# Two seams of a two-layer transformer block: an expert, a query and a value projection in other places

## The chip, the cores and the metric

The kernel runs on one core of one Trainium2 chip. The metric is the device time of one execution in microseconds; times are given as the median of several runs. A granted clock of 1.00 in the profile is TensorE at 2.4 GHz, 0.50 is 1.2 GHz.

## What is computed

The input x is 2 batches of 512 tokens of 128 values, with a context of 2 batches of 154 tokens of 96 values. Four sub-layers are added to x in turn, each on a layer-normalised x:

```python
x = x + cross_attention_0(layernorm(x), ctx)   # 16 heads of 64, masked keys
x = x + moe_0(layernorm(x))                    # 8 experts, top 2, plus a shared expert
x = x + cross_attention_1(layernorm(x), ctx)   # 8 heads of 64
x = x + block_1(layernorm(x))                  # self attention, 16 heads of 8, then 8 experts, top 2
```

Of moe_0, each expert's output is `silu(x @ up_e + b_e) @ down_e`, weighted by a gate weight per token (zero for all but two experts) and summed; the shared expert is added to every token. All of it is in float32, but for the self attention's scores, whose operands are split into bf16 parts.

## The kernel before, in words

Nothing is scheduled by a compiler here: each engine has its own program, written out by hand, and the engines meet at semaphores. PE (TensorE) runs the matmuls and transposes, ACT (ScalarE) the exponentials and half of the copies out of PSUM, DVE (VectorE) maxima, divisions, sums and the other half, POOL (GpSimd) small statistics, SP (SyncE) only issues DMAs. Each engine takes its instructions strictly in the order written.

**Banks.** PSUM is handed out in rings. `claim(ring, key)` on PE takes the next bank of a ring and, if that bank was in use, waits until its last reader has released it. Ring S is the two double banks S0, S1; T is T0, T1; K is T0, T1, C0, C1; W is T0, T1, C1; A is C0. The rings share banks, so a claim in T may have to wait for a reader of a bank that was claimed through W or K. `filled(engine, key)` waits for PE's result, `freed(key)` is the release, `taken(engine, key)` waits for that release.

**The first layer's experts, batch 1** (`ffn0`). PE issues `expert(1, e)` for e = 0 to 7: four groups of 128 tokens, in ring K (L577). DVE follows with `expert(1, e)`, four instructions `x += y * weight` (L1429). The shared expert and the bias rows are one more K bank, `shared(1)` (L587, L591), which DVE adds with `downs(0, 1, ...)` (L1452). Among these the next sub-layer is begun: queries of batch 0 (L394, ring K), and the first two tiles of its scores (`scores(xa[1], 0)` and `(…, 1)`, L409, ring S). Before, PE's order after expert 5 is: scores 0, queries 2 and 3, shared, scores 1, expert 6, expert 7. DVE's is: expert 5, maxima 0, query 3, shared sum, maxima 1, divide 0, expert 6; expert 7 follows inside the first step of the cross attention.

**The second cross attention** (`cross1`, `step`). It has 16 tiles t: batch, then block of 128 queries, then group of 4 heads. Step t on PE issues scores of tile t+2 (L409), turns the probabilities of tile t (L418, ring T; it waits for DVE's division L1251), and multiplies tile t-1 with the values (L441); every second step turns and multiplies the keys past 128 as well (L428, L451). DVE's step t is maxima of t+2 (L1240), divide t+1 (L1249, L1251), sums of a finished row (L1264), copies of the rests (L1256). ACT's is the copy of tile t (L932) and the exponentials of t+2 (L923). Batch 1's four queries (L394, ring T) are put one behind each of the steps 3 to 6; ACT copies queries 0 and 2 (L888), DVE queries 1 and 3 (L1199). The scores of tile 9, which step 7 issues, read queries 2 and 3.

**The self attention** (`self_attention`). A unit u is one batch and 4 heads; there are 8. Scores are needed twice: `score_pair` (L724, ring S, two matmuls) feeds DVE's row maxima (`pair_maxima`, L1504), which go by POOL, PE, ACT and a DMA into the operands of unit u; then the transposed scores (`sst`, L792, ring W, with a claim for each of four heads in each of four key blocks kt) go through ACT's exponentials (L1103) into the value matmuls (L737). The pairs run ahead of the units: 11 pairs before unit 0, then in unit 0 four in kt = 0 (two behind its second `sst`, two at its end) and three in each kt after that. In unit 0, `warm("W", 4)` issues four matmuls of no use at the end of each kt, ahead of the pairs there. `value_rows(b)` (PE L707, ACT L904) projects the values of a batch, in ring T; those of batch 1 are needed by unit 4. `rounding(1, 1)` (ACT L899) and `third_parts(1)` (DVE L1217) split batch 1's queries and keys, which SP stores and loads again in another order (L1730, L1742).

Counted through the program, 84 claims of ring T come ahead of that of batch 1's `value_rows`, so its bank is T0, and 12 of ring W ahead of unit 0, so the four `sst` of kt = 0 take T0, T1, C1, T0 and those of kt = 1 T1, C1, T0, T1. The edit changes neither count: the queries are the same four claims.

Of the kernel before, what the change touches and what calls it, by code (L numbers as in the profile page):

```python
# [43 lines left out]
def build(nc, t, out):  # L44
# [9 lines left out]
    E = t["L0_ffn_up_w"].shape[0]  # L54
# [11 lines left out]
    with ctx:  # L66
# [234 lines left out]
        def _(pe):  # L301
# [214 lines left out]
            def cross1():  # L516
                a = xa[1]
                for t in range(len(a.tiles)):
                    step(a, t)
                    if t == 2:  # L520
                        xt(2, 1, "T")
                    if 3 <= t < 7:
                        query(a, 1, t - 3)
                last_step(a)
                value_rows(0)

# [101 lines left out]
            def ffn0():  # L628
                up0(0, 2)
                context_rows(xa[1], "k", range(0, 2), "K")  # L630
                up0(0, 3)
                context_rows(xa[1], "k", range(2, 4), "K")
                context_rows(xa[1], "v", range(0, 2), "K")
                up0(0, 4)
                context_rows(xa[1], "v", range(2, 4), "K")
                folded_values(xa[1], 0, 0)
                xt(1, 1, "K")
                folded_values(xa[1], 0, 1)
                gate(0, 1, "K")
                up0(1, 0)  # L640
                up0(1, 1)
                expert(0, 0)
                expert(0, 1)
                bias_rows(0)
                for k in range(2, E // 2 + 1):
                    up0(1, k)
                    expert(0, 2 * k - 2)
                    expert(0, 2 * k - 1)
                shared(0)
                folded_values(xa[1], 1, 0)  # L650
                for e in range(E):
                    expert(1, e)
                    if e == 1:
                        bias_rows(1)
                    if e == 2:
                        folded_values(xa[1], 1, 1)
                    if e == 3:
                        xt(2, 0, "S")
                    if e == 4:
                        query(xa[1], 0, 0, "S")  # L660
                        query(xa[1], 0, 1, "S")
                    if e == 5:
                        scores(xa[1], 0)
                        query(xa[1], 0, 2, "K")
                        query(xa[1], 0, 3, "K")
                        shared(1)
                        scores(xa[1], 1)

# [59 lines left out]
            def self_attention():  # L728
# [50 lines left out]
                warm("W", 3)  # L779
                queries_keys(1)  # L780
                score_pair()
                value_rows(1)
                for u in range(len(uu)):
                    b, g = uu[u]
                    if g == 0:
                        taken(pe, ("vs", b))
                    pe.wait_ge(mrow_ready, 16 * 4 * (u + 1))
                    for kt in range(QT):
                        for j in range(G4):
                            c, r = (G4 * g + j) // 2, slice(64 * (j % 2), 64 * (j % 2) + TERMS + 2)  # L790
                            ps = claim("W", ("sst", u, kt, j))
                            mm(ps[:, :], stackk[b][r, c, kt * P:(kt + 1) * P], stackq[b][r, c, :],  # L792
                               start=True, stop=True).then_inc(full(("sst", u, kt, j)), 1)
                            if j == 1:
                                for _ in range(PAIRS[u][kt][0]):
                                    score_pair()
                            if j % 2 and kt == 0 and u:
                                values(u - 1, QT - 1, j // 2)
                            if j == 1 and (u, kt) in UPS and kt == 0:
                                up1_half(*UPS[u, kt])  # L800
                            if j == 1 and kt == 1:
                                claim("A", ("spv", u))
                                values(u, 0, 0)
                            if j == 3 and kt == 1:
                                if u:
                                    back(u - 1)
                                values(u, 0, 1)
                            if j % 2 and kt >= 2:
                                values(u, kt - 1, j // 2)
                            if j == 1 and (u, kt) in UPS and kt:  # L810
                                up1_half(*UPS[u, kt])
                        if kt == 1 and u + 1 < len(uu):
                            maxima(u + 1)
                        if u and g == 0 and kt == 2:
                            row_outT(b - 1)
                        if u and g == 0 and kt == 3:
                            row_project(b - 1)
                        if u == 0:
                            warm("W", 4)
                        for _ in range(PAIRS[u][kt][1]):  # L820
                            score_pair()
                        ffn1_first(u, kt)
# [28 lines left out]
        def _(act):  # L851
# [220 lines left out]
            def self_attention():  # L1072
                uu, G = units, HS // G4

                def maxima(u):
                    ps = filled(act, ("smT", u))
                    if u >= 2:
                        act.wait_ge(mrow_ready, 16 * 4 * (u - 1))
                    cp(mT[:, u % 2, :], ps[0:8, 0:256].bitcast(BF16)).then_inc(freed(("smT", u)), 1)

                def back(u):
                    ps = filled(act, ("spv", u))
                    cp(OS[:, u % 2, :], ps[:, :]).then_inc(freed(("spv", u)), 1)  # L1083

                def row_outT(b):
                    ps = filled(act, ("onT", b))
                    cp(OT[:, b, :], ps[:, :]).then_inc(freed(("onT", b)), 1)

                maxima(0)
                xt(3, 1)  # L1090
                rounding(1, 0)
                value_rows(1)
                for u in range(len(uu)):
                    b, g = uu[u]
                    for kt in range(QT):
                        if u:
                            if kt < QT - 1:
                                act.wait_ge(p_used, 3 * (u - 1) + kt + 1)
                            else:
                                filled(act, ("spv", u - 1))  # L1100
                        for j in range(G4):
                            ps = filled(act, ("sst", u, kt, j))
                            A.activation(PT[:, 4 * kt + j, :], ps[:, :], ACT.Exp, scale=SSCALE)\  # L1103
                                .then_inc(freed(("sst", u, kt, j)), 1)
                            if j == 1 and (u, kt) in UPS:
                                up1_half(*UPS[u, kt])
                        if kt == 0 and u:
                            back(u - 1)
                        if u == 0 and kt == 0:
                            rounding(1, 1)  # L1110
                        if kt == 1 and u + 1 < len(uu):
                            maxima(u + 1)
                        if u and g == 0 and kt == 2:
                            row_outT(b - 1)
                        ffn1_first(u, kt)
                back(len(uu) - 1)
                row_outT(B - 1)
# [23 lines left out]
        def _(dve):  # L1141
# [187 lines left out]
            def cross1():  # L1329
                a = xa[1]  # L1330
                for t in range(len(a.tiles)):
                    if t == 12:
                        remainders(0)
                    step(a, t)
                    if t == 0:
                        expert(1, E - 1)
                        taken(dve, ("dx", 1, E - 1))
                        statistics(2, 1)
                    if t == 1:
                        normalise(2, 1)  # L1340
                    if 3 <= t < 7 and t % 2 == 0:
                        query(a, 1, t - 3)
                    if t == 9:
                        normalise(3, 0)
                    if t == 13:
                        third_parts(0)
# [107 lines left out]
            def ffn0():  # L1454
# [11 lines left out]
                taken(dve, ("dn", 0, 0))  # L1466
                statistics(2, 0)
                for e in range(E - 1):
                    expert(1, e, ("dn", 0, 1) if e == 6 else None)
                    if e == 1:  # L1470
                        normalise(2, 0)
                    if e == 5:
                        maxima(xa[1], 0)
                        query(xa[1], 0, 3)
                        downs(0, 1, ("dx", 1, 5))
                        maxima(xa[1], 1)
                        divide(xa[1], 0)

            def ffn1_first(u, kt):
                u -= len(units) - 2  # L1480
# [316 lines left out]
```

## Time and profile before

| | us |
|---|---|
| median of 3 runs | 383.66 |
| lowest, highest | 381.51, 384.52 |
| profiled execution, its time | 383.85 |
| profiled execution, its span | 382.1 |
| PE busy | 353.6 (93%) |
| DVE busy | 274.9 (72%) |
| ACT busy | 241.6 (63%) |
| POOL busy | 52.4 (14%) |

The span runs from the first to the last instruction of the trace; the 1.75 us between it and the execution's time lie around it. "Busy" counts waiting for nothing, but for PE it also counts the `warm` matmuls. Matmuls overlap, and the profile models their ends, so that the distance from one start to the next says more than a duration. The mean granted clock of TensorE is 0.989.

### The profile page before, as it was taken

How to read it: one execution, taken by the hardware profiler on the slowest of the kernel's cores; microseconds unless marked ns; L12 is line 12 of the kernel's file. 1: busy time of each engine (PE TensorE's matmuls, PEld its weight loads, DVE VectorE, ACT ScalarE, POOL GpSimd, SP SyncE). 2: the span in 40 equal slices, each digit the busy share in tenths (PEclk: the TensorE clock that was granted, in tenths of full speed). 3: DMA queues.
4: the chain of work that ended last, by engine and by line, in shares of the span. 5: the costliest groups of instructions: out<-in, count | busy, mean ns of one | idle time of the engine just before them, and what ended most of it. 6: DMA issues, size and time to landing. Idle time of an engine off the chain costs nothing.

```text
span 382.1 us, 7619 instructions
## 1 busy us (share of the span) xinstructions
PE 353.6 (93%) x2737; PEld 223.3 (58%) x2737; DVE 274.9 (72%) x843; ACT 241.6 (63%) x700; POOL 52.4 (14%) x91
## 2 busy tenths in 40 slices
PE   7889999999999999999799999979889999899995
PEld 2456877777888667787676876322323343333645
DVE  1476988787978553795987887977899979742452
ACT  2357787676878657426575872164789988877130
POOL 3000462001100020011183202000000001100110
PEclk9999999999999999999999999998999999999997
DMA  7950000000000000000000037043130000000010
GB/s 173 288 133 1 2 2 1 2 1 2 3 1 2 3 0 2 0 3 0 1 3 2 0 115 202 18 138 91 21 86 3 2 3 3 3 1 2 0 29 27
DMA packets 15172, 13.03 MB, mean 34 GB/s; under 512 B 3040, under 2 KB 13503, under 8 KB 15135
## 3 DMA queue, kind: packets, MB, share of 16 engines
q1 hardware_dynamic: 14286, 11.51, 11.7%
q10 hardware_dynamic: 849, 1.04, 1.1%
q8 instruction: 22, 0.36, 0.4%
q14 instruction: 15, 0.12, 0.1%
HBM read 8.80 MB, written 3.67 MB: 33 GB/s over the span
## 4 chain that ended last, share of the span: by engine, by line
PE 65%; DVE 25%; ACT 5%; issue 2%; DMA 1%; ACTq 0%; POOL 0%; DVEq 0%; POOLq 0%
DVE mx L1504 8%; PE pC L441 8%; PE pC L737 7%; PE pS L409 5%; PE pT L418 5%; PE pT L394 4%; PE pS L544 3%; PE pS L381 3%; DVE prob L1251 3%; PE pS L623 2%; PE pS L724 2%; PE pT L368 2%; ACT R L1103 2%; DVE prob L1230 2%; PE pC L451 2%
## 5 line engine op out<-in xcount | busy, mean ns | idle before, releaser
L1504 DVE TENSOR_REDUCE mx<-pS 128x2 f32<-128x1024 f32 x64 | 74.3, 1216 | 7.4 <-PE pS L724 7.2
L919 ACT ACTIVATE prob<-prob,nm 128x154 f32<-128x154 f32 x128 | 52.6, 413 | 4.6 <-DVE nm L1230 4.5
L1103 ACT ACTIVATE R<-pT 128x512 f32<-128x512 f32 x84 | 47.9, 599 | 11.1 <-PE pT L792 10.0
L441 PE MATMUL pC<-space,turned 128*128 128x128 f32 x384 | 50.7, 275 | 0.0
L441 PEld LDWEIGHTS pC<-space,turned 128*128 128x128 f32 x384 | 46.8, 192 | 1.0 <-issue 1.0
L932 ACT COPY turned<-pT 128x512 f32<-128x512 f32 x48 | 28.1, 586 | 25.1 <-PE pT L418 24.9
L737 PE MATMUL pC<-R,space 128*32 128x256 f32 x512 | 41.6, 398 | 1.9 <-ACT prob L1083 1.7
L1251 DVE TENSOR_TENSOR prob<-prob,rz 128x616 f32<-128x616 f32 x48 | 39.5, 823 | 1.6
L409 PE MATMUL pS<-space,R 64*128 64x154 f32 x384 | 37.6, 314 | 2.6 <-DVE R L1199 2.6
L1230 DVE CUSTOM_DVE_ANT_0 prob<-pS,maskb 128x154 f32<-128x154 f32 x128 | 32.9, 313 | 8.4 <-PE pS L409 8.0
L418 PE MATMUL pT<-ident,prob 128*128 128x128 f32 x192 | 31.3, 285 | 6.2 <-DVE prob L1251 3.3
L409 PEld LDWEIGHTS pS<-space,R 64*128 64x128 f32 x384 | 27.2, 186 | 15.3 <-issue 10.8
L724 PE MATMUL pS<-space 48*128 48x512 bf16 x128 | 25.2, 386 | 6.4 <-DVE mx L1504 6.4
L1103 ACT ACTIVATE R<-pC 128x512 f32<-128x512 f32 x44 | 26.3, 599 | 4.7 <-PE pC L792 4.1
L418 PEld LDWEIGHTS pT<-ident,prob 128*128 128x128 f32 x192 | 20.2, 141 | 15.1 <-issue 8.7
L923 ACT ACTIVATE prob<-pS,nm 128x154 f32<-128x154 f32 x64 | 24.1, 396 | 4.9 <-DVE nm L1240 4.9
L792 PE MATMUL pT<-space 50*128 50x512 bf16 x84 | 24.9, 388 | 0.8 <-ACT space L904 0.8
L919 ACT ACTIVATION_READ_ACCUMULATOR prob<-prob,nm 128x1 f32 x128 | 24.0, 188 | 0.0
L1594 POOL TENSOR_SCALAR ve<-mv 128x4 f32<-128x4 f32 x8 | 1.8, 228 | 152.4 <-DVE mv L1157 80.5
L724 PEld LDWEIGHTS pS<-space 48*128 48x128 bf16 x128 | 6.2, 93 | 25.7 <-DVE mx L1504 13.6
L737 PEld LDWEIGHTS pC<-R,space 128*32 128x32 f32 x512 | 10.3, 109 | 18.8 <-issue 13.3
L394 PE MATMUL pT<-xT,space 128*128 128x512 f32 x36 | 18.6, 602 | 0.4 <-ACT turned L932 0.4
(234 smaller groups left out, 602.3 us busy)
## 6 DMA issues: line engine op xcount, KB each, us to landing
parts_scratch<-space SPq DMA_DIRECT2D x6, 256.0 KB, 2.4
space<-parts_scratch SPq DMA_DIRECT2D x8, 192.0 KB, 4.0
space<-parts_scratch SPq DMA_DIRECT2D x4, 288.0 KB, 5.5
parts_scratch<-space SPq DMA_DIRECT2D x2, 384.0 KB, 2.6
parts_scratch<-space SPq DMA_DIRECT2D x6, 128.0 KB, 1.7
x<-in_x_dram SPq DMA_DIRECT2D x2, 256.0 KB, 6.7
space<-in_L_xattn_Wq_dram ACTq DMA_DIRECT2D x2, 256.0 KB, 7.8
space<-in_L_xattn_Wo_dram SPq DMA_DIRECT2D x1, 512.0 KB, 10.0
```

What stands on the lines that cost most here:

```text
L394: mm(ps[:, 0:S], a.Wq[:, c * P:(c + 1) * P], xT[:, b, :], start=True, stop=True).then_inc(full(("q", n, b, c)), 1)
L409: last = mm(ps[:, 512 * i + T * j:512 * i + T * (j + 1)], a.QT[b][r, c, q * P:(q + 1) * P], a.KT[r, c, b, :], start=True, stop=True, skip_ ...
L418: last = tr(ps[:, j * P:(j + 1) * P], prob[:, k % PSLOTS, CHUNK[j]:CHUNK[j] + P], ident[:, :])
L441: last = mm(ps[:, 0:D], turned[:, k % 3, j * P:(j + 1) * P], a.VO[:, b, g, j, :], start=(g == 0 and j == 0), stop=False, skip_group_check= ...
L724: last = mm(ps[:, 512 * i:512 * i + 512], stackq[b][r, c, q * P:(q + 1) * P], stackk[b][r, c, :], start=True, stop=True)
L737: last = mm(pv[STRIP * j:STRIP * (j + 1), w], VS[b][:, kt, G4 * g + j, :], PT[:, 4 * kt + j, w], start=(kt == 0 and half == 0), stop=(kt = ...
L919: last = A.activation(p, p, ACT.Exp, bias=nm[:, k % 4, j:j + 1], scale=-1.0, accum_out=z[:, k % 4, j:j + 1])
L932: cp(turned[:, k % 3, :], ps[:, :]).then_inc(freed(("pt", n, t)), 1)
L1103: A.activation(PT[:, 4 * kt + j, :], ps[:, :], ACT.Exp, scale=SSCALE)\
L1230: last = V.tensor_tensor_reduce(prob[:, t % PSLOTS, j * TP:j * TP + T], ps[:, c:c + T], maskb[:, q, :], -1.0, LARGEST, ALU.add, ALU.min, n ...
L1251: tt(o, o, rz[:, k % 4, :].unsqueeze(2).broadcast_to([P, G4, T]), ALU.mult).then_inc(p_ready, 1)
L1504: V.tensor_reduce(mx[:, u % 2, k // 2, j:j + 2], ps[:, :].rearrange("p (i k) -> p i k", i=2), AX.X, ALU.max).then_inc(freed(("ss", u, k)), 1)
```

## The change

On PE: the fourth query of batch 1 goes from behind step 6 to behind step 5 of the second cross attention; `expert(1, 6)` goes ahead of `shared(1)` and `scores(xa[1], 1)`; batch 1's `value_rows` go from ahead of unit 0 to the end of its kt = 0, ahead of `warm` and of the last two pairs of that kt. On ACT: the copy of those value rows goes behind the exponentials of kt = 0, ahead of `rounding(1, 1)`. On DVE: expert 6 and the division of tile 0 go ahead of the shared sum and the maxima of tile 1, so that x takes expert 6, the shared sum, expert 7, and the wait `before=("dn", 0, 1)` moves from expert 6 to expert 7; query 3 goes a step up as on PE. No instruction is added or removed.

```diff
--- before.py
+++ after.py
@@ -519,8 +519,10 @@
                     step(a, t)
                     if t == 2:
                         xt(2, 1, "T")
-                    if 3 <= t < 7:
+                    if 3 <= t < 6:
                         query(a, 1, t - 3)
+                    if t == 5:
+                        query(a, 1, 3)
                 last_step(a)
                 value_rows(0)
 
@@ -663,6 +665,7 @@
                         scores(xa[1], 0)
                         query(xa[1], 0, 2, "K")
                         query(xa[1], 0, 3, "K")
+                    if e == 6:
                         shared(1)
                         scores(xa[1], 1)
 
@@ -779,7 +782,6 @@
                 warm("W", 3)
                 queries_keys(1)
                 score_pair()
-                value_rows(1)
                 for u in range(len(uu)):
                     b, g = uu[u]
                     if g == 0:
@@ -815,6 +817,8 @@
                             row_outT(b - 1)
                         if u and g == 0 and kt == 3:
                             row_project(b - 1)
+                        if u == 0 and kt == 0:
+                            value_rows(1)
                         if u == 0:
                             warm("W", 4)
                         for _ in range(PAIRS[u][kt][1]):
@@ -1089,7 +1093,6 @@
                 maxima(0)
                 xt(3, 1)
                 rounding(1, 0)
-                value_rows(1)
                 for u in range(len(uu)):
                     b, g = uu[u]
                     for kt in range(QT):
@@ -1107,6 +1110,7 @@
                         if kt == 0 and u:
                             back(u - 1)
                         if u == 0 and kt == 0:
+                            value_rows(1)
                             rounding(1, 1)
                         if kt == 1 and u + 1 < len(uu):
                             maxima(u + 1)
@@ -1333,13 +1337,13 @@
                         remainders(0)
                     step(a, t)
                     if t == 0:
-                        expert(1, E - 1)
+                        expert(1, E - 1, ("dn", 0, 1))
                         taken(dve, ("dx", 1, E - 1))
                         statistics(2, 1)
                     if t == 1:
                         normalise(2, 1)
-                    if 3 <= t < 7 and t % 2 == 0:
-                        query(a, 1, t - 3)
+                    if t in (4, 5):
+                        query(a, 1, 2 * t - 7)
                     if t == 9:
                         normalise(3, 0)
                     if t == 13:
@@ -1466,15 +1470,15 @@
                 taken(dve, ("dn", 0, 0))
                 statistics(2, 0)
                 for e in range(E - 1):
-                    expert(1, e, ("dn", 0, 1) if e == 6 else None)
+                    expert(1, e)
                     if e == 1:
                         normalise(2, 0)
                     if e == 5:
                         maxima(xa[1], 0)
                         query(xa[1], 0, 3)
-                        downs(0, 1, ("dx", 1, 5))
-                        maxima(xa[1], 1)
-                        divide(xa[1], 0)
+                divide(xa[1], 0)
+                downs(0, 1, ("dx", 1, E - 2))
+                maxima(xa[1], 1)
 
             def ffn1_first(u, kt):
                 u -= len(units) - 2
```

## Rows read from the trace of the kernel before

**Rows 1.** The page, part 4: the chain that ended last, by engine.
```profile
PE 65%; DVE 25%; ACT 5%; issue 2%; DMA 1%; ACTq 0%; POOL 0%; DVEq 0%; POOLq 0%
```

**Rows 2.** Timeline at the first seam; columns: start us, us, engine, line, what [idle before <-releaser].
```profile
181.25 0.79 PE L409 MATMUL pS<-space,R 64*128 64x154 f32 x8
181.43 0.69 DVE L1452 TENSOR_TENSOR x<-x,pC 128x512 f32<-128x512 f32 x1 [1.55 <-PE pC L591]
...
182.09 0.80 DVE L1240 TENSOR_REDUCE nm<-pS 128x4 f32<-128x616 f32 x1
...
183.95 0.79 PE L409 MATMUL pS<-space,R 64*128 64x154 f32 x8
...
184.39 0.21 ACT L923 ACTIVATION_READ_ACCUMULATOR prob<-pS,nm 128x1 f32 x1
...
184.80 0.80 DVE L1240 TENSOR_REDUCE nm<-pS 128x4 f32<-128x616 f32 x1
...
185.51 0.17 DVE L1249 RECIPROCAL rz<-z 128x4 f32<-128x4 f32 x1
...
186.43 1.12 DVE L1429 SCALAR_TENSOR_TENSOR x<-pT,comb,x 128x128 f32<-128x128 f32 x4
...
187.69 0.63 PE L418 MATMUL pT<-ident,prob 128*128 128x128 f32 x4 [1.64 <-DVE x L1429]
```

**Rows 3.** Timeline of the second cross attention around batch 1's queries.
```profile
202.28 1.02 PE L394 MATMUL pT<-xT,space 128*128 128x512 f32 x2
202.48 0.42 DVE L1256 COPY rests<-pT 128x256 f32<-128x256 f32 x1
...
203.24 0.80 PE L409 MATMUL pS<-space,R 64*128 64x154 f32 x8
...
204.08 0.80 DVE L1240 TENSOR_REDUCE nm<-pS 128x4 f32<-128x616 f32 x1 [1.17 <-PE pS L409]
...
205.79 1.02 PE L394 MATMUL pT<-xT,space 128*128 128x512 f32 x2
...
206.85 0.69 DVE L1199 TENSOR_SCALAR R<-pT 128x512 f32<-128x512 f32 x1
...
207.65 0.79 PE L409 MATMUL pS<-space,R 64*128 64x154 f32 x8 [0.83 <-DVE R L1199]
```

**Rows 4.** Timeline of unit 0 of the self attention.
```profile
250.19 1.16 PE L707 MATMUL pT<-Ws,xT 128*128 128x128 f32 x8
...
251.87 8.00 DVE L1504 TENSOR_REDUCE mx<-pS 128x2 f32<-128x1024 f32 x7
...
252.11 0.39 PE L792 MATMUL pT<-space 50*128 50x512 bf16 x2 [0.77 <-ACT space L904]
...
253.68 1.04 PE L322 MATMUL pT<-identb 128*128 128x512 bf16 x4
...
254.27 0.59 ACT L1103 ACTIVATE R<-pT 128x512 f32<-128x512 f32 x1
...
254.65 0.39 PE L724 MATMUL pS<-space 48*128 48x512 bf16 x2
...
258.10 1.08 PE L737 MATMUL pC<-R,space 128*32 128x256 f32 x8
...
262.52 3.49 DVE L1504 TENSOR_REDUCE mx<-pS 128x2 f32<-128x1024 f32 x3 [1.46 <-PE pS L724]
...
264.12 0.64 PE L737 MATMUL pC<-R,space 128*32 128x256 f32 x8
```

**Rows 5.** Stretches of one microsecond: busy us of each engine, granted clock (PEclk), DMA.
```profile
256.00:257.00 1.00, 0.39 (x4) 0.10 (x2) 1.00 (x2) 0.96 (x2) 0.00 (x0) 1.00 0.73 242
257.00:258.00 1.00, 0.34 (x2) 0.10 (x2) 1.00 (x2) 0.12 (x1) 0.00 (x0) 0.90 0.85 283
258.00:259.00 1.00, 1.00 (x10) 0.20 (x8) 1.00 (x2) 0.00 (x0) 0.20 (x1) 0.50 0.00 0
...
261.00:262.00 1.00, 1.00 (x6) 0.33 (x4) 0.06 (x1) 0.57 (x1) 0.00 (x0) 0.89 0.46 151
```

## The prediction

> **What bounds the kernel now.** The page comes first: of the chain that ended last, 65% is on PE, 25% on DVE, 5% on ACT [rows 1]. The engines' shares of busy time don't say what a moved instruction is worth; so I read the timeline at each of the three places that the diff touches, and asked there which wait ends last.
>
> At the first seam two engines arrive together. PE issues without a hole up to the scores of tile 2 at 183.95, and DVE's maxima of that tile start at 184.80 [rows 2]. Those 0.85 us are also what lies between scores and maxima for tile 8 (203.24 to 204.08) [rows 3], so the start at 184.80 is set by PE as much as by DVE. From there DVE leads: maxima, division of tile 1 (185.51), expert 7 (186.43 to 187.55), and PE waits 1.64 us for the bank that expert 7 holds, until 187.69 [rows 2].
>
> In the second cross attention PE waits 0.83 us ahead of the scores of tile 9 at 207.65, for DVE's copy of query 3, which began at 206.85 because its matmuls began only at 205.79 [rows 3].
>
> In unit 0 of the self attention DVE is the bound: from 251.87 it runs seven maxima of 1.14 us without a hole, to 259.87 [rows 4]. PE has time between pairs, and ahead of the unit it waits 0.77 us for ACT's copy of the value rows [rows 4]. Then PE is the late one: its clock stands at 0.90 on average from 257 to 258, at 0.50 from 258, and at 0.89 from 261 to 262 [rows 5], so for about 3.4 us it ran at 1.2 GHz. Eight value matmuls take 1.08 us there and 0.64 us at 2.4 GHz, and the next maxima wait 1.46 us for their pair, until 262.52 [rows 4].
>
> **The first seam, part by part.** No instruction is added or removed, so on PE the scores of tile 2 stay at 183.95: expert 6, shared, scores 1, expert 7 are the same work in another order. Between the scores of tile 1 (181.25) and of tile 2 (183.95) lie 2.70 us [rows 2], which are those scores and two experts. A score tile takes 0.7 to 0.8, so an expert is about 1.0. Put ahead of the shared matmuls, expert 6 makes shared and scores 1 later by 1.0. DVE, which waited 1.55 us for shared until 181.43 [rows 2], fills that hole with expert 6 (1.1) and the division (1.0), then takes the shared sum at about 182.4 and the maxima of tile 1 at 182.25 + 0.85 = 183.1 instead of 182.09. It is done at 183.9 and has a new hole until 184.80, where the maxima of tile 2 start as before. The saved idle time comes back one instruction later. ACT's exponentials of tile 1 ended at 184.60, 2.51 us after the start of its maxima [rows 2]; now they end at 185.6, just behind the end of tile 2's maxima, and the division that began at 185.51 begins at 185.6 to 185.7. Expert 7, with PE's wait behind it, is late by the same 0.1. Bounds: the hole is won whole, -1.55; or the delay of scores 1 goes through whole, +1.0. I take +0.1, as both ends come from rows a few lines away. ACT has cover: its copy of tile 0 waits for those exponentials, but the next one has 1.6 us of PE's wait to hide in.
>
> **The query.** Query 3 now follows query 2 at once. A query takes PE 0.96 (202.28 to 203.24) [rows 3]. Its bank is that of the rests, which DVE has copied by 202.90, so it starts at about 203.2, and the scores of tile 8 move from 203.24 to 204.15, and all of step 6 with them. DVE's copy of the query falls into the 1.17 us in which DVE had nothing to do ahead of 204.08 [rows 3], and ends at 204.9, as the maxima of tile 8 become possible. ACT's copies of queries 0 and 2 stay where they are. The turning of tile 6 needs query 2's bank, which ACT copies behind the exponentials of tile 7, by 203.9, before 204.85; that of tile 7 needs query 3's, free at 204.9, before 207.2. At the end of step 6 the query no longer follows: with 205.79 as the old start of query 3 and 0.9 of delay, the scores of tile 9 start at about 206.6 instead of 207.65. DVE's row sum ends near 207.7, so its maxima of tile 9 start at 207.7 instead of 208.5 and have caught up with PE a tile later. Gain 1.1; bounds are nothing (another wait takes the place) and 1.7 (0.83 of wait and 0.96 of query both gone, which the work of the query excludes). What follows, the roundings, SP's stores and loads, the first pairs, hangs on this chain and moves with it.
>
> **The value rows.** Taking them from ahead of unit 0 removes eight matmuls (1.16) [rows 4] and PE's 0.77 of wait. It brings nothing: DVE has no hole from 251.87 on [rows 4], and that start is set by DVE's own remainders of batch 1, not by the value rows. The third and fourth `sst` stand behind two pairs whose banks DVE frees, so the fourth exponential stays where it is, from 254.27 to 254.86.
>
> In their new place they cost. Their bank is T0, which the fourth `sst` of kt = 0 holds until that exponential ends. PE takes its program in order, so behind the waiting instruction stand eight matmuls, four warm ones, and the two pairs that DVE needs next. Start 254.86 + 0.1 = 254.95; value rows 1.0; warm 0.97 (253.68 to 254.65) [rows 4]; so the next pair starts at 256.9 instead of 254.65. DVE wanted it at 251.95 + 3 x 1.14 = 255.35 and gets it at 256.9 + 0.4 = 257.3: a hole of 2.0 us. Each later pair waits for the bank of the pair two before it, and the values and the `sst` stand between them in order, so nothing in the unit makes it up. On ACT the value copy (0.6) waits for the matmuls until 256.05, then `rounding(1, 1)` (1.1) ends at 257.8, 1.9 later than before; the third parts, which follow the maxima on DVE, are 2.0 later anyway. SP's queue moves as a whole: batch 1's stores, unit 1's maxima rows, the loads for unit 4, needed only several units on. Bounds: -0.8 (the wait gone, nothing else) to +2.0 at full clock; I take +2.0, as each step of it is a bank or an order in the program.
>
> **The clock.** Ahead of the fall in the profile PE was busy 0.39 and 0.34 of a microsecond in two that follow each other [rows 5], with no single hole of a microsecond. Now there are two such thin places: 250.3 to 254.95, which lost its value rows (about 1.2 us of work left in it), and 257.7 to 259.7, where PE waits for DVE as before. A fall costs less than the 1.7 that 3.4 us at half pace give, and at the ratio 0.64 to 1.08 [rows 4] 1.4; I take 1.3. The profiled execution had one fall here; the likeliest is one fall again, in the first place or the second: +0. Bounds: none -1.3, two +1.3.
>
> The Trainium skill (TensorE: Matmul & The Clock Gate, "Why this matters for your kernels") blames a long single idle gap between bursts of matmuls for such drops. The trace disagrees here: the clock fell behind two microseconds that each held some work [rows 5]. By the page neither place would fall, and the sum would be 383.6.
>
> **The sum**, against the profiled execution (span 382.1, time 383.85; 0.2 above the median): 383.85 + 0.1 - 1.1 + 2.0 = 384.85, say 384.9. This is 1.0 us or 0.3% slower. A measurement of this kernel can tell about 1%, so I forecast no difference that can be told.
>
> **The rivals.** (a) Two falls. The first thin place is thinner than the one that fell, and the value rows and warm matmuls would then run at 1.2 GHz right in DVE's hole: 386.2. If the low clock lasts through both places without a rise between, value rows, warm and pairs all double: a further 1.2 on top, 387.4; and where the query's gain fails as well it is 388.5, over 1% slower. It decides when the next pair starts later than about 258.5.
> (b) No fall, by luck of where the thin places lie: 384.9 - 1.3 = 383.6. For it: the value rows and warm matmuls now stand closer to the maxima's hole. Against it: the first thin place.
> (c) On the other side, faster than before: the value rows are hidden. For it speaks that PE has holes in unit 0 and waited 0.77 for their copy. The place is the bank wait: if the next pair still starts by 254.95, DVE sees nothing, and the time is 383.85 + 0.1 - 1.1 = 382.8, and 381.5 without the fall. Against it: the fourth exponential ends at 254.86, and 2 us of matmuls follow.
> (d) The first seam gives what it looks like: DVE's 1.55 goes and stays gone; 384.9 - 1.6 = 383.3. Against it: PE's scores of tile 2 can't come earlier.
>
> **How the numbers follow.** Forecast 0.50; (a) 0.24, of it 0.09 above 387.5; (b) 0.12; (c) 0.09, of it 0.03 below 379.8 with the scatter of the runs (381.5 to 384.5 before); (d) 0.05. The range from 382.2 to 387.4 holds (a) at two falls, (b), (d) and most of (c). Faster by over 1% 0.03, slower by over 1% 0.09, within 0.88.
>
> **What would show it.** Right: DVE's wait ahead of the shared sum shorter, but a hole of 0.9 ahead of the maxima of tile 2, and PE's wait of 1.6 for expert 7 still there; PE's wait on query 3 gone and the stretch from tile 9 on 1.0 earlier; value rows start within 0.2 of the end of the fourth exponential, and a DVE hole of 2 us behind its third maxima of unit 0. Wrong: maxima of unit 0 without a hole through the value rows, or the first matmuls of tile 2 earlier against expert 5.

## The result, and the profile after

| | before | after |
|---|---|---|
| median of 12 runs, us | 381.44 | 386.34 |
| lowest, highest | 380.63, 384.52 | 383.82, 388.29 |
| profiled execution: time, span | 383.85, 382.1 | 386.61, 384.8 |

The changed kernel is slower: ratio 1.0108, 95% interval 1.0081 to 1.0135, about 4.1 us; the two medians are 4.9 apart. The forecast was 384.9 and a loss of 1.0. The time lies in the range; the loss is four times the one forecast, and a little over the 1% inside which the forecast had put 0.88 of its chance. The median of before is 2.2 us lower than that of the three runs that stood ahead of the prediction. Here and below, ratios and averages leave out executions more than 1.5% above the kernel's fastest (one each of before, seam_only, rows_bank and rows_late).

The two profiled executions differ by 2.8 us, in time and in span (382.06 and 384.82 before rounding). Distances between the same instructions split this up. The first scores of the first cross attention start at 16.03 before and 16.78 after: 0.75 of start-up that the change doesn't touch. The rest is four stretches.

**The first seam.** Timeline of the changed kernel, columns as in [rows 2]; expert 5's matmuls, then what answers to [rows 2].

```profile
176.12 1.05 PE L579 MATMUL pC<-dnw,R 128*128 128x128 f32 x8
...
180.80 1.13 DVE L1433 SCALAR_TENSOR_TENSOR x<-pC,comb,x 128x128 f32<-128x128 f32 x4 [0.20 <-PE pC L579]
...
183.04 0.69 DVE L1456 TENSOR_TENSOR x<-x,pC 128x512 f32<-128x512 f32 x1 [0.19 <-PE pC L593]
...
183.71 0.80 DVE L1244 TENSOR_REDUCE nm<-pS 128x4 f32<-128x616 f32 x1
...
184.68 0.79 PE L409 MATMUL pS<-space,R 64*128 64x154 f32 x8
...
185.52 0.80 DVE L1244 TENSOR_REDUCE nm<-pS 128x4 f32<-128x616 f32 x1 [1.01 <-PE pS L409]
...
186.24 0.18 DVE L1253 RECIPROCAL rz<-z 128x4 f32<-128x4 f32 x1
...
187.18 1.12 DVE L1433 SCALAR_TENSOR_TENSOR x<-pT,comb,x 128x128 f32<-128x128 f32 x4
...
188.44 0.63 PE L418 MATMUL pT<-ident,prob 128*128 128x128 f32 x4 [1.38 <-DVE x L1433]
```

DVE's wait ahead of the shared sum has fallen from 1.55 to 0.19, and 1.01 stands ahead of the maxima of tile 2 in its place: those still start 0.84 behind the scores. The division of tile 1 is 0.72 behind the start of those maxima (0.71 before), expert 7 follows, and PE waits 1.38 for it. From expert 5's matmuls to that turn it is 12.31 before (175.38 to 187.69) and 12.32 after. The start of it before:

```profile
175.38 1.05 PE L577 MATMUL pC<-dnw,R 128*128 128x128 f32 x8
```

**The query.** The same kernel, for [rows 3].

```profile
203.05 1.88 PE L394 MATMUL pT<-xT,space 128*128 128x512 f32 x4
...
204.86 0.80 PE L409 MATMUL pS<-space,R 64*128 64x154 f32 x8
204.97 0.69 DVE L1203 TENSOR_SCALAR R<-pT 128x512 f32<-128x512 f32 x1 [1.29 <-PE pT L394]
...
207.51 0.79 PE L409 MATMUL pS<-space,R 64*128 64x154 f32 x8
```

PE's wait of 0.83 ahead of the scores of tile 9 is gone. From the scores of tile 7 to those of tile 9 it is 7.70 before (199.95 to 207.65) and 6.79 after (200.72 to 207.51): 0.91 won. Tile 7's scores before:

```profile
199.95 0.79 PE L409 MATMUL pS<-space,R 64*128 64x154 f32 x8
```

**Unit 0.** The same kernel, for [rows 4].

```profile
249.71 0.39 PE L727 MATMUL pS<-space 48*128 48x512 bf16 x2
...
251.71 3.48 DVE L1508 TENSOR_REDUCE mx<-pS 128x2 f32<-128x1024 f32 x3
...
251.85 0.39 PE L727 MATMUL pS<-space 48*128 48x512 bf16 x2 [1.38 <-DVE space L1211]
...
253.38 0.63 PE L794 MATMUL pC<-space 50*128 50x512 bf16 x1
...
254.54 0.59 ACT L1106 ACTIVATE R<-pT 128x512 f32<-128x512 f32 x1
...
255.19 2.08 PE L710 MATMUL pT<-Ws,xT 128*128 128x128 f32 x8 [1.17 <-ACT R L1106]
...
257.06 1.91 PE L322 MATMUL pT<-identb 128*128 128x512 bf16 x4
...
258.90 1.00 PE L727 MATMUL pS<-space 48*128 48x512 bf16 x4
...
259.55 4.62 DVE L1508 TENSOR_REDUCE mx<-pS 128x2 f32<-128x1024 f32 x4 [4.37 <-PE pS L727]
...
266.90 3.49 DVE L1508 TENSOR_REDUCE mx<-pS 128x2 f32<-128x1024 f32 x3 [1.53 <-PE pS L727]
...
271.37 3.49 DVE L1508 TENSOR_REDUCE mx<-pS 128x2 f32<-128x1024 f32 x3 [0.98 <-PE pS L727]
```

And one-microsecond stretches of it, columns as in [rows 5].

```profile
250.00:251.00 1.00, 0.47 (x4) 0.12 (x2) 0.50 (x1) 1.00 (x3) 0.00 (x0) 1.00 0.00 0
251.00:252.00 1.00, 0.15 (x2) 0.10 (x2) 1.00 (x3) 0.88 (x2) 0.00 (x0) 1.00 0.65 211
252.00:253.00 1.00, 0.26 (x4) 0.02 (x4) 1.00 (x2) 0.00 (x0) 0.00 (x0) 0.95 1.04 351
253.00:254.00 1.00, 1.00 (x4) 0.10 (x4) 1.00 (x2) 0.00 (x0) 0.00 (x0) 0.50 0.68 224
...
256.00:257.00 1.00, 1.00 (x6) 0.99 (x6) 0.00 (x0) 0.00 (x0) 0.00 (x0) 0.50 0.00 0
...
259.00:260.00 1.00, 1.00 (x6) 0.19 (x5) 0.45 (x1) 0.00 (x0) 0.00 (x0) 0.63 0.69 228
260.00:261.00 1.00, 0.28 (x4) 0.10 (x2) 1.00 (x2) 0.85 (x2) 0.00 (x0) 1.00 0.89 296
...
264.00:265.00 1.00, 1.00 (x10) 0.48 (x6) 1.00 (x3) 0.67 (x2) 0.00 (x0) 0.50 0.00 0
```

The seven maxima that ran without a hole from 251.87 are now three and four with a hole of 4.37 us. The value rows wait 1.17 us for the fourth exponential, which ends at 255.13, as worked out; but they take 1.87 us to the first warm matmul (forecast 1.0), the warm ones 1.84 to the pairs (forecast 0.97). The clock is why: the stretch from 250 to 253, which the value rows have left, holds 0.47, 0.15 and 0.26 us of PE's work, the clock goes to 0.50 there and stays until 259.7, over all the matmuls that DVE is waiting for. Even the third and fourth `sst` (253.38, 0.63 us instead of 0.38) feel it: the fourth exponential starts 2.83 behind the eleventh pair's maxima, 2.40 before (251.87 to 254.27). The clock falls once more, for the values and the warm matmuls from 263.1 to 266.6. From the eleventh pair's maxima to the second trio of maxima it is 15.12 us before and 19.66 after: 4.54 lost. That trio before:

```profile
266.99 3.48 DVE L1504 TENSOR_REDUCE mx<-pS 128x2 f32<-128x1024 f32 x3 [0.98 <-PE pS L724]
```

**The rest.** From that trio to the end: 115.1 before, 113.4 after. Nothing of the change is there; the execution of before had a second fall of the clock near the end (373.9 to 377.3), the one after had none. Of the profiles of the experiments below, the two with a fall in that place, query_only and steady, take 115.1 too, the other nine 113.4 to 113.5: such a fall costs 1.6. Sum: 0.75 + 0.01 - 0.91 + 4.54 - 1.6 = 2.8.

### The profile page after: what moved, and what is told of

It reads as the page before. It is cut to its first block, busy times and chain, and to the rows that moved or that the text cites. A ratio compares the mean times of both kernels' runs of the same rounds, so it can differ in the third digit from the quotient of the medians.

```text
span 384.8 us, 7619 instructions
## 1 busy us (share of the span) xinstructions
PE 355.3 (92%) x2737; PEld 223.8 (58%) x2737; DVE 275.1 (71%) x843; ACT 241.4 (63%) x700; POOL 52.4 (14%) x91
## 4 chain that ended last, share of the span: by engine, by line
PE 67%; DVE 23%; ACT 5%; issue 2%; DMA 1%; ACTq 0%; POOL 0%; DVEq 0%; POOLq 0%
PE pC L441 8%; DVE mx L1508 7%; PE pC L740 6%; PE pS L409 5%; PE pT L418 5%; PE pT L394 4%; PE pS L546 3%; PE pS L381 3%; DVE prob L1255 3%; PE pS L727 3%; ACT R L1106 2%; PE pT L368 2%; DVE prob L1234 2%; PE pC L451 2%; PE pS L625 2%
```

## The experiments

The theory: the seam gives nothing, the query 0.9, and the loss is all at the value rows, of which 2.0 is their place in PE's order and the rest TensorE's clock. The rivals: the order alone; a cost at the seam; the bank of the value rows. Ratios are to the kernel before, run on the same chip beside each; since they carry the scatter of clock and start-up, each profile is read by the stretch in unit 0 as well (eleventh pair's maxima to the second trio). The hole is the one between the third and the fourth of those seven maxima. The last column is over all the runs: each has a mean granted clock on record, and twice what that lacks of 1.00, times the span, is the time that TensorE spent at 1.2 GHz; in brackets the same for the runs of before beside it.

| kernel | ratio, 95% interval | stretch, us | DVE's hole in its maxima | clock low in it, from to | low in all, us per run |
|---|---|---|---|---|---|
| before | 1 | 15.12 | none | 257.8 to 261.2 | 3.2 |
| after | 1.0108 (1.0081 to 1.0135) | 19.66 | 4.37 | 252.9 to 259.7, 263.1 to 266.6 | 11.8 |
| query_only | 1.0001 (0.9972 to 1.0029) | 13.93 | none | never | 3.9 (2.7) |
| seam_only | 1.0036 (1.0005 to 1.0066) | 13.93 | none | never | 4.9 (2.7) |
| rows_only | 1.013 (1.0083 to 1.0178) | 18.85 | 3.58 | 256.2 to 259.6, 263 to 266.4 | 10.5 (2.7) |
| rows_fill | 1.0074 (1.0041 to 1.0107) | 17.23 | 1.96 | 258.1 to 261.5 | 7.5 (2.7) |
| rows_bank | 1.0023 (0.9981 to 1.0064) | 16.29 | 2.27 | 251.3 to 254.7 | 6.7 (3.0) |
| rows_late | 0.9968 (0.993 to 1.0006) | 15.26 | 1.24 | 253 to 256.4 | 4.2 (4.3) |
| rows_late_fill | 0.9998 (0.9966 to 1.0031) | 14.18 | none | never | 3.0 (3.0) |
| steady | 0.9995 (0.996 to 1.003) | 13.93 | none | never | 2.9 (3.0) |
| seam_early7 | 0.996 (0.9928 to 0.9992) | 15.18 | none | 255.3 to 258.7 | 3.3 (3.0) |
| best | 0.9912 (0.9884 to 0.9941) | 14.18 | none | never | 1.8 (4.3) |
| best_steady | 0.9925 (0.9895 to 0.9955) | 13.93 | none | never | 0.3 (4.3) |

### query_only: the query's step alone

```diff
-                    if 3 <= t < 7:
+                    if 3 <= t < 6:
                         query(a, 1, t - 3)
+                    if t == 5:
+                        query(a, 1, 3)
```

(with DVE's copy to match)

> The kernel before with the query's step alone. Theory 1 (the loss is all at the value rows): PE's wait of 0.8 us on query 3 goes, about 1.0 us faster than before, ratio 0.997. Theory 2 (the loss comes from batch 1's query delaying the scores of tile 8): no gain or up to 1 us slower. The profile should have the scores of tile 9 start 1.0 us earlier against those of tile 7.

Tile 7's scores to tile 9's: 201.07 to 207.87, 6.80 us against 7.70, so the 0.9 is there. The runs can't show it: ratio 1.0001, with an interval of 0.3% to each side. The profile decides for theory 1 as to the place, and the time is inconclusive; its runs spent 1.2 us more at low clock than those beside them.

### seam_only: the first seam alone

```diff
                         query(xa[1], 0, 3, "K")
+                    if e == 6:
                         shared(1)
...
-                        downs(0, 1, ("dx", 1, 5))
-                        maxima(xa[1], 1)
-                        divide(xa[1], 0)
+                divide(xa[1], 0)
+                downs(0, 1, ("dx", 1, E - 2))
+                maxima(xa[1], 1)
```

> The kernel before with the first seam's order alone. Theory 1: the hole of 1.55 us on DVE ahead of the shared sum moves to the maxima of tile 2 (about 1 us), and the time stays, within 0.2 us of before, ratio 1.000 to 1.001. Rival: the hole's 1.5 us are won, ratio 0.996. Third: the later scores of tile 1 cost 1 us, ratio 1.003.

From expert 5's matmuls to the second turn: 173.91 to 186.33, 12.42. Beside the 12.31 of before that is 0.1, of which 0.08 lies ahead of the scores of tile 0 (1.14 between those two here, 1.06 before), where the order is the same. The rival that the hole's 1.5 us are won is out. The runs say 1.0036, as the third theory did, and the lower end of their interval, 1.0005, just leaves out no change; but the profile has no 1.4 us that the seam could have cost, nor the third theory's 1.0. I put the rest to the clock, whose falls the runs didn't draw evenly (one of its 12 runs had a mean clock of 1.00, against 9 of the 29 of before, and they average 4.9 us at low clock against 2.7); that is argued, not shown.

### rows_only: the value rows alone

```diff
                 score_pair()
-                value_rows(1)
                 for u in range(len(uu)):
...
+                        if u == 0 and kt == 0:
+                            value_rows(1)
                         if u == 0:
                             warm("W", 4)
```

(with ACT's copy to match)

> The kernel before with the value rows' place alone. Theory 1 (bank wait and order, plus TensorE's clock falling in the stretch that lost its matmuls): 4.5 to 6 us slower than before, ratio 1.012 to 1.016, with a granted clock of 0.50 while value rows and warm matmuls run. Rival (order alone): 2.0 us slower, ratio 1.005, and a clock of 1.00 there.

Ratio 1.013, 5.0 us: the whole loss, as theory 1 has it. Here the clock fell only at 256.2, with the value rows begun, and was low for 3.4 us: a hole of 3.58 instead of 4.37. PE and DVE in its timeline:

```profile
252.89 3.47 DVE L1505 TENSOR_REDUCE mx<-pS 128x2 f32<-128x1024 f32 x3
...
255.94 1.87 PE L707 MATMUL pT<-Ws,xT 128*128 128x128 f32 x8 [1.17 <-ACT R L1103]
...
257.60 1.91 PE L322 MATMUL pT<-identb 128*128 128x512 bf16 x4
...
259.94 2.35 DVE L1505 TENSOR_REDUCE mx<-pS 128x2 f32<-128x1024 f32 x2 [3.58 <-PE pS L724]
```

### rows_fill: four warm matmuls where the value rows were

```diff
                 score_pair()
+                warm("W", 4)
                 for u in range(len(uu)):
```

on top of the changed kernel.

> The changed kernel with four warm matmuls (about 1 us) put where the value rows were, ahead of unit 0. Theory 1 (order 2.0, the clock the rest): the clock stays at 1.00 through the value rows, DVE's hole in unit 0 shrinks from 4.4 to about 2.0 us, and the time is about 1 us above before, ratio 1.002 to 1.005 (against 1.011 for the changed kernel). Rival (the cost is the place of the value rows alone, whatever the clock): it stays at ratio 1.011.

This run separates order and clock. Its timeline:

```profile
248.03 1.04 PE L322 MATMUL pT<-identb 128*128 128x512 bf16 x4
...
249.71 3.47 DVE L1509 TENSOR_REDUCE mx<-pS 128x2 f32<-128x1024 f32 x3
...
252.11 0.59 ACT L1107 ACTIVATE R<-pT 128x512 f32<-128x512 f32 x1
...
252.76 1.16 PE L710 MATMUL pT<-Ws,xT 128*128 128x128 f32 x8 [1.17 <-ACT R L1107]
...
253.75 1.03 PE L322 MATMUL pT<-identb 128*128 128x512 bf16 x4
...
254.71 0.60 PE L727 MATMUL pS<-space 48*128 48x512 bf16 x4
...
255.14 4.62 DVE L1509 TENSOR_REDUCE mx<-pS 128x2 f32<-128x1024 f32 x4 [1.96 <-PE pS L727]
```

The value rows wait the same 1.17 us, but run at full clock: 0.99 and 0.96 instead of 1.87 and 1.84, and the hole is 1.96 where the prediction said 2.0. The fourth exponential is 2.40 behind the maxima again, as before. So in this execution the clock stayed up with four useless matmuls in the old place; that it isn't a single lucky profile is borne out by the runs, which spend 7.5 us at low clock on average against 11.8 for the changed kernel. The ratio went from 1.0108 to 1.0074, less than expected: the clock still falls, only later (258.1 to 261.5), and takes its 1.3 from the next key block (17.23 is 13.93 + 2.0 + 1.3).

### rows_bank: another bank for the value rows

```diff
-            def value_rows(b):
-                ps = claim("T", ("vs", b))
+            def value_rows(b, ring="T"):
+                ps = claim(ring, ("vs", b))
...
-                            value_rows(1)
+                            value_rows(1, "A")
```

(ring A is the bank C0), on top of the changed kernel.

> The changed kernel with the value rows claimed in C0 instead of T0, so that they don't wait for the fourth exponential. Theory 1 (start of the value rows set by that bank, and the clock thin ahead of them): they start about 1.2 us earlier, right behind the fourth sst, and DVE's hole in unit 0 (4.4 us in the changed kernel) shrinks by 1.2 to 2, depending on the clock; time 1.5 us below the changed kernel, ratio to before 1.006 to 1.009. Rival (the matmuls in the way, not the bank): the hole stays above 4 us.

Timeline of rows_bank:

```profile
251.81 0.63 PE L794 MATMUL pT<-space 50*128 50x512 bf16 x1
...
252.37 2.08 PE L710 MATMUL pC<-Ws,xT 128*128 128x128 f32 x8
...
254.24 1.27 PE L322 MATMUL pT<-identb 128*128 128x512 bf16 x4
...
255.44 0.61 PE L727 MATMUL pS<-space 48*128 48x512 bf16 x4
...
255.87 4.62 DVE L1508 TENSOR_REDUCE mx<-pS 128x2 f32<-128x1024 f32 x4 [2.27 <-PE pS L727]
```

The wait of 1.17 is gone, and the value rows start 0.56 behind the fourth `sst`. DVE's hole is 2.27 with the clock low over the value rows (1.87), against 4.37 with the clock low and the bank wait. So the bank wait is worth 1.2, and the other 0.9 is that the clock rose again within the warm matmuls (1.20 us instead of 1.84) and ahead of the pairs; the rival is out. The ratio, 1.0023, came out lower than expected, with an interval of 0.4% to each side.

### rows_late, and rows_late_fill

```diff
-                        if u == 0 and kt == 0:
-                            value_rows(1)
                         if u == 0:
                             warm("W", 4)
                         for _ in range(PAIRS[u][kt][1]):
                             score_pair()
+                        if u == 0 and kt == 0:
+                            value_rows(1)
```

on top of the changed kernel; rows_late_fill has the four warm matmuls of rows_fill as well.

> The changed kernel with the value rows behind the last two pairs of kt = 0, and nothing in their old place. Theory (two terms at the value rows: their place in PE's order, 2.0 us, and the clock): the order's term is gone, so DVE has its pairs in time or nearly; but the stretch ahead of unit 0 is still thin, the clock still falls there in most executions, and the value rows run at 1.2 GHz. From the eleventh pair's maxima to the trio of key block 2: 14 to 16 us (13.9 at full clock without a hole, 19.7 in the changed kernel), ratio 1.000 to 1.004. Rival (with the order mended the clock doesn't matter): 13.9 and ratio 0.998.

> The changed kernel with the value rows behind the last two pairs of kt = 0 instead of ahead of warm and pairs, and four warm matmuls in their old place. Theory 1: DVE has its pairs in time, no hole through the value rows, which now fill PE's own holes, and the clock stays at 1.00: the stretch from the eleventh pair's maxima (the seven in a row) to the trio of key block 2 takes 13.9 to 14.1 us against 15.1 in the profile of before and 19.7 in that of the changed kernel; time 1 us below before, ratio 0.996 to 1.000. Rival (value rows in unit 0 cost wherever they stand): ratio 1.004 or more.

Timeline of rows_late:

```profile
253.15 0.61 PE L727 MATMUL pS<-space 48*128 48x512 bf16 x2 [0.74 <-DVE mx L1508]
...
254.12 1.89 PE L322 MATMUL pT<-identb 128*128 128x512 bf16 x4
...
255.94 0.83 PE L727 MATMUL pS<-space 48*128 48x512 bf16 x4
256.60 4.62 DVE L1508 TENSOR_REDUCE mx<-pS 128x2 f32<-128x1024 f32 x4 [1.24 <-PE pS L727]
```

With the value rows behind the pairs there is still a hole of 1.24, and now no value rows are in the way: it is the four warm matmuls at low clock, 1.82 instead of 0.97, and the `sst` ahead of them, which make their start 0.4 later against the maxima. The fall ahead makes even the old order late. With the fill DVE runs its seven maxima in 8.00 us again and the stretch is 14.18, just above the 13.9 to 14.1 expected and 0.25 above the best seen: the trio behind the seven maxima waits 0.51 for its pair instead of 0.27. The run times (0.9968 and 0.9998, intervals of 0.4% and 0.3% to each side) don't tell these two apart, and rows_late's is lower than expected; its profile has the fall that was expected. Three of its ten runs had a mean clock of 1.00 and so no fall anywhere; in which place the others had theirs stays open.

### steady: keeping the clock up in the kernel before

```diff
                         for _ in range(PAIRS[u][kt][1]):
                             score_pair()
+                        if u == 0 and kt == 0:
+                            warm("W", 3)
```

with the query's step, on the kernel before.

> The kernel before with the query's step, and three more warm matmuls behind the last pairs of unit 0's kt = 0, where PE is thin ahead of the fall seen in the profile of before. Theory 1 (the fall is what one execution in two or three pays there, 1.2 us): no fall in unit 0 and the lower half of before's spread, ratio 0.995 to 0.998. Rival: extra matmuls delay the sst and cost as much as they save, ratio 1.000.

No fall in unit 0 in its profile, the stretch 13.93, but one near the end (371.6 to 374.7); the ratio is 0.9995 (0.996 to 1.003), so the gain expected of it didn't show. That three matmuls prevent the fall is not shown by one profile, since query_only had none either, and over the runs they changed nothing: 2.9 us at low clock, 3.0 in the runs of before beside them.

### seam_early7: expert 7 into the new hole

```diff
                 maxima(xa[1], 1)
+                expert(1, E - 1, ("dn", 0, 1))
...
                     if t == 0:
-                        expert(1, E - 1, ("dn", 0, 1))
                         taken(dve, ("dx", 1, E - 1))
```

on DVE, with the seam's and the query's part of the change and the value rows in their old place.

> The kernel before with the seam's order and the query's step, and on DVE expert 7 too ahead of the maxima of tile 2, in the hole of 1.0 us which the seam's order leaves there. Theory (that hole is the only thing to be won at the seam): from expert 5's matmuls to the second turn of the cross attention 11.6 to 11.8 us instead of 12.3, time 1.4 to 1.7 us below before with the query's 0.9, ratio 0.996. Rival (later maxima of tile 2 take it back): 12.3, ratio 0.998.

Timeline of seam_early7:

```profile
181.63 0.80 DVE L1243 TENSOR_REDUCE nm<-pS 128x4 f32<-128x616 f32 x1
...
182.71 1.13 DVE L1431 SCALAR_TENSOR_TENSOR x<-pT,comb,x 128x128 f32<-128x128 f32 x4 [0.28 <-PE pT L579]
...
183.76 0.79 DVE L1243 TENSOR_REDUCE nm<-pS 128x4 f32<-128x616 f32 x1
...
185.52 0.66 PE L418 MATMUL pT<-ident,prob 128*128 128x128 f32 x4 [0.53 <-DVE prob L1254]
```

DVE's hole of 1.01 is gone ahead of the maxima of tile 2, and 0.28 stands ahead of expert 7. Those maxima are 0.3 later against their scores (1.16 behind them), but expert 7's 1.1 no longer follows them: the second turn waits for the division only, and from expert 5's matmuls to it are 11.48 us instead of 12.31: 0.83 won. With the query 1.7; the ratio is 0.996, 1.5 us.

### best and best_steady: all that held

best is the changed kernel with expert 7 as in seam_early7 and the value rows as in rows_late_fill; best_steady is seam_early7 with the three warm matmuls of steady, the value rows in their old place.

> The changed kernel with all three mended: expert 7 on DVE ahead of the maxima of tile 2, the value rows behind the pairs of kt = 0, four warm matmuls in their old place. Theory (the terms add: query -0.9, seam -0.8, clock kept at 1.00 in unit 0): about 2 us below before, ratio 0.993 to 0.997. Rival: the gains don't add, ratio 0.998.

> The kernel before with the seam's order and expert 7 in the hole, the query's step, the value rows left where they were, and three more warm matmuls behind the pairs of unit 0's kt = 0. Theory: the same -1.7 as for seam_early7, and no fall of the clock in unit 0, ratio 0.993 to 0.997; as fast as best within 0.5 us, since the place of the value rows gives nothing. Rival (the moved value rows do give something): best is 1 us faster than this.

best: 378.97 median of 8 runs, ratio 0.9912 (0.9884 to 0.9941), beats both kernels; best_steady: 380.3 of 6 runs, 0.9925 (0.9895 to 0.9955). The gap between them is inside both intervals, so that the place of the value rows gives nothing stands as far as this can tell; in the stretch best is 0.25 longer (14.18 against 13.93). Both gain 3 us, more than the 1.7 of the query and the seam. The rest goes with the clock: both profiles have a mean of 1.00, and their runs spend 1.8 and 0.3 us at low clock against 4.3 of before beside them. best_steady differs from seam_early7 by the three warm matmuls alone, and has 0.3 against 3.3, but on another chip, and in steady the same matmuls did nothing; whether they hold the clock stays open.

## Why the prediction was right, and where not

- **The seam (+0.1).** Right, 0.0 measured: PE and DVE arrive together at tile 2's maxima, the hole moved there (1.01; forecast 0.9), PE's wait for expert 7 stayed (1.38; forecast 1.6). seam_early7 shows that hole to be what was to be won.
- **The query (-1.1).** Right in mechanism, 0.9 measured.
- **The value rows (+2.0).** Right, and to a tenth where the clock is held: hole 1.96 in rows_fill. The bank (T0), the wait for the fourth exponential and the order behind it are as told; taking the rows out of the old place moved the maxima nowhere, and the fourth exponential only by way of the clock (2.40 behind the maxima in rows_fill as before, 2.83 in the changed kernel).
- **The clock (+0): the step that failed.** The prediction named the thin place, 250.3 to 254.95, and then took "one fall again, in the first place or the second: +0". Three things in that were wrong. The falls add rather than replace each other: the profile of after has low clock in both places. The first one lasted 6.8 us (252.9 to 259.7), twice the 3.4 from which the price of 1.3 was worked out. And it comes over matmuls that DVE waits for: it makes 2.4 us of hole (4.37 - 1.96), of which 0.4 is the later fourth exponential, 0.9 the value rows, 0.9 the warm matmuls and the rest the pairs. In rows_only, 3.4 us of low clock in that place made 1.6 (3.58 - 1.96), so the place alone adds little to the 1.3 of a fall among the values; most of the surplus is the length. The stretch of after is 5.7 us longer than the 13.93 of an execution without a fall: 2.0 of order, 2.4 of hole at low clock, 1.3 of the second fall. The Trainium skill (TensorE: Matmul & The Clock Gate, "Why this matters for your kernels") looks for one long idle gap between bursts, by which the clock would have stayed up in both places; the trace disagrees, since PE's longest wait ahead of the fall at 252.9 is 1.38 us.
- **Not only in the profile.** All 12 runs of the changed kernel had low clock, 11.8 us of it on average, against 3.2 in the 82 of before. Over those 82 a microsecond more of it goes with 0.35 us more time (a straight line), so that 8.6 us more would be 3.0, and 2.0 - 0.9 + 3.0 gives 4.1, as measured. That is an estimate: the slope says nothing of where the falls lie.
- **The rival that came.** Rival (a), two falls at 386.2, had 0.24 and came nearest to the 386.34 measured. Its sign, the next pair later than about 258.5, is there (258.90).
- **The starting point, and luck.** The sum was made against an execution that had itself lost 1.2 us to a fall in unit 0 (15.12 against 13.93) and 1.6 near the end, and that lies 2.4 above the median of 12 runs. A fall in unit 0 isn't in every execution with the value rows in their old place (query_only and seam_only had none), so "+0" compared with a bad case. Over the 82 runs of before that went with the experiments, the 19 with a mean clock of 1.00 average 380.5 us, and the 44 at 0.996 average 382.9. That the time missed by only 1.4 is luck: a starting point 2.4 too high made up for a loss set too low, and likewise 386.2 for rival (a), which gives a loss of 2.3. From the median of 12 runs the same sum would have said 382.4, and missed by 3.9.

## What to carry to other kernels

Work that moves off an idle-looking stretch of TensorE may have been what held its clock: price a move by what runs next on PE, at half clock, if another engine is waiting for it, and for each place where the clock may fall. When a wait is taken away from an engine, look for the place where that engine next meets another; the hole is often just there, and can be filled. And when a kernel's runs spread by 1%, find out from the stretches which losses the profiled execution happened to have before summing against it.

## What the runs showed of the hardware

- The clock fell behind stretches in which PE was never idle for 2 us: at 257.8 before (0.64, 0.39, 0.34 us busy in the three microseconds ahead), at 252.9 after (0.47, 0.15, 0.26). But such a stretch doesn't always bring a fall: query_only had 0.64, 0.48 and 0.26 in the place where before fell, and rows_fill 0.26, 0.58 and 0.24 from 250 to 253, and both stayed at 1.00 there. What decides is not shown.
- The start-up differs by 2.5 us between executions: over the 13 profiles the first scores start between 14.6 us (seam_only) and 17.1 us (query_only), with the same code ahead of them.
- In one kernel the clock was low for 3.4 us over matmuls that VectorE waited for and cost 1.6 us (rows_only); a fall near the end, as long, cost 1.6, and one among the values 1.2 to 1.3.
- Eight value matmuls of 128 by 128 in float32 take 0.99 us at 2.4 GHz and 1.87 at 1.2; four bf16 ones of 512 columns 0.96 and 1.84.
